# A sum of two input quarters made by accumulating loads

## What was changed

A21's quarter is loaded straight to S1's place by the main queue. GpSimd then issues, for each of the four steps, a load of A22 from HBM that adds to what stands there. The plain load of A22 stays, for PG. A21 is loaded once more, four times 512 KB, behind the weights of steps 12 to 15, for S3. VectorE's four additions for S1 go.

```diff
+        s1_begun = [sem(f"s1_begun{j}") for j in range(STEPS)]
+        s1_summed = [sem(f"s1_summed{j}") for j in range(STEPS)]
...
-            return sum(m // STEPS in (PC, PE_, PD, PF) for m in range(n + 1))
+            return sum(m // STEPS in (PE_, PD, PF) for m in range(n + 1))
...
+            def load_s1(j):
+                kh, bh = X_HALVES[A21]
+                k = kh * 8 + 2 * j
+                sp.dma_start(sig_part(j), xT[k:k + 2, :, bh * NB:(bh + 1) * NB].rearrange("a p n -> p a n")
+                             ).then_inc(s1_begun[j], 16)
...
                 if 2 <= n < 2 + 2 * STEPS:
-                    load_x((A21, A22)[n % 2], (n - 2) // 2)
+                    if n % 2 == 0:
+                        load_s1((n - 2) // 2)
+                    else:
+                        load_x(A22, (n - 3) // 2)
+                if 0 <= n - 12 < STEPS:
+                    load_x(A21, n - 12)
...
+        @block.gpsimd
+        def _(gp):
+
+            for j in range(STEPS):
+                kh, bh = X_HALVES[A22]
+                k = kh * 8 + 2 * j
+                gp.wait_ge(s1_begun[j], 16)
+                gp.dma_start(sig_part(j), xT[k:k + 2, :, bh * NB:(bh + 1) * NB].rearrange("a p n -> p a n"),
+                             accum_op=ALU.add).then_inc(s1_summed[j], 16)
...
-                if i in (PC, PE_, PD, PF):
+                if i == PC:
+                    eng.wait_ge(s1_summed[j], 16)
+                elif i in (PE_, PD, PF):
                     eng.wait_ge(x_combined, x_combinings(n))
...
-                if i == PC:
-                    dve.wait_ge(x_loaded[A21][j], 16)
-                    dve.wait_ge(x_loaded[A22][j], 16)
-                    nc.vector.tensor_tensor(sig_part(j), x_part(A21, j), x_part(A22, j), ALU.add
-                                            ).then_inc(x_combined, 1)
                 if i == PE_:
...
+                    dve.wait_ge(s1_summed[j], 16)
...
                 if i == PF:
+                    dve.wait_ge(x_loaded[A21][j], 16)
```

## The program it belongs to

```python
sum_emb = sae_features @ emb                       # 1024x2048 @ 2048x512
sum_sq = sae_features * sae_features @ (emb * emb)
interaction = 0.5 * (sum_emb * sum_emb - sum_sq)
h = relu(interaction @ mlp1_w.T + mlp1_b)
interaction_out = h @ mlp2_w.T + mlp2_b
linear_out = sae_features @ linear_w.T + linear_b
return linear_out + interaction_out                # 1024x512, float32
```

## Baseline

| | before |
|---|---|
| time, median of 3 runs | 298.39 us (297.9 to 300.49) |
| time of the profiled execution | 298.69 us |
| its span | 296.9 us |
| TensorE (PE) busy | 288.0 us, 97% |
| VectorE (DVE) busy | 166.0 us, 56% |
| ScalarE (ACT) busy | 136.5 us, 46% |
| GpSimd (POOL) busy | 0.2 us |
| DMA, whole span | 44.26 MB, mean 149 GB/s |
| granted TensorE clock | 1.00 |

### One profiled run, no edit

One profiled execution on the slowest core, in us unless ns is written; L12 is line 12 of the kernel. 1 busy time (PEld: TensorE's weight loads), 2 busy tenths in 40 slices (PEclk: granted clock), 3 DMA queues, 4 the chain that ended last, 5 costly groups with the idle time before them and its releaser, 6 DMA issues.

```text
span 296.9 us, 3222 instructions
## 1 busy us (share of the span) xinstructions
PE 288.0 (97%) x1267; PEld 235.6 (79%) x1267; DVE 166.0 (56%) x172; ACT 136.5 (46%) x167; POOL 0.2 (0%) x4
## 2 busy tenths in 40 slices
PE   6799999799999999999999999999999999999996
PEld 2588888588888888888888888888888888888885
DVE  2656369999757689977643242545332439322332
ACT  2536542445454442542565854947646414544000
POOL 0000000000000000000000000000000000000000
PEclk9999999999999999999999999999999999999999
DMA  6999988342322675229466354353420000000222
GB/s 214 373 373 372 365 295 245 100 140 72 121 94 81 200 210 182 79 99 301 196 250 245 108 180 137 120 181 125 138 76 1 0 0 2 1 0 0 79 100 106
DMA packets 31103, 44.26 MB, mean 149 GB/s; under 512 B 2288, under 2 KB 20976, under 8 KB 31088
## 3 DMA queue, kind: packets, MB, share of 16 engines
q1 hardware_dynamic: 30512, 43.53, 43.5%
q10 hardware_dynamic: 576, 0.52, 0.6%
HBM read 41.95 MB, written 2.10 MB: 148 GB/s over the span
## 4 chain that ended last, share of the span: by engine, by line
PE 81%; DMA 10%; DVE 3%; SPq 3%; issue 1%; ACT 1%; DVEq 0%; ACTq 0%
PE psum L258 66%; PE psum L341 15%; DMA w_raw<-linT 10%; SPq L210 2%; DVE sta_lo L503 2%; DVE sig L469 1%; ACT sta_hi L377 1%; DVE mov_lo L506 0%; SPq L198 0%; SPq L216 0%; DVE s L520 0%; DVE lin L587 0%; SPq L225 0%; DVE tau L498 0%; DVEq L518 0%
## 5 line engine op out<-in xcount | busy, mean ns | idle before, releaser
L258 PE MATMUL psum<-mov_hi,sta_hi 128*128 128x512 f32 x352 | 136.8, 391 | 4.8 <-DVE s L520 1.9
L258 PE MATMUL psum<-mov_hi,sta_lo 128*128 128x512 f32 x352 | 136.1, 389 | 0.0
L258 PE MATMUL psum<-mov_lo,sta_hi 128*128 128x512 f32 x352 | 136.0, 389 | 0.0
L258 PEld LDWEIGHTS psum<-mov_hi,sta_hi 128*128 128x128 f32 x352 | 66.0, 188 | 20.7 <-issue 2.5
L258 PEld LDWEIGHTS psum<-mov_hi,sta_lo 128*128 128x128 f32 x352 | 66.0, 188 | 14.2 <-DVE sta_lo L529 0.4
L258 PEld LDWEIGHTS psum<-mov_lo,sta_hi 128*128 128x128 f32 x352 | 66.1, 188 | 13.7
L546 DVE TENSOR_TENSOR sta_lo<-sig,sta_hi 128x512 fp32r<-128x512 f32 x16 | 11.1, 693 | 54.0 <-ACT sta_hi L419 54.0
L377 ACT CAST sta_hi<-w_raw 128x1024 fp32r<-128x1024 f32 x19 | 20.0, 1053 | 46.0 <-PE psum L258 38.1
L503 DVE TENSOR_TENSOR sta_lo<-w_raw,sta_hi 128x1024 fp32r<-128x1024 f32 x19 | 23.3, 1224 | 23.0 <-ACT sta_hi L377 23.0
L414 ACT ACTIVATE mov_hi<-x 128x1024 fp32r<-128x1024 f32 x16 | 17.0, 1060 | 30.8 <-PE psum L258 30.8
L506 DVE TENSOR_TENSOR mov_lo<-x,mov_hi 128x1024 fp32r<-128x1024 f32 x19 | 23.1, 1217 | 0.0
(11 more groups left out here) (49 smaller groups left out, 203.9 us busy)
## 6 DMA issues: line engine op xcount, KB each, us to landing
x<-xT SPq DMA_DIRECT2D x31, 512.0 KB, 7.0
w_raw<-emb SPq DMA_DIRECT2D x35, 256.0 KB, 2.9
w_raw<-linT SPq DMA_DIRECT2D x35, 256.0 KB, 4.4
sig<-emb SPq DMA_DIRECT2D x16, 256.0 KB, 3.4
outT<-lin SPq DMA_DIRECT2D x7, 256.0 KB, 2.0
w_raw<-w1T SPq DMA_DIRECT2D x1, 1024.0 KB, 5.3
w_raw<-w2T SPq DMA_DIRECT2D x1, 1024.0 KB, 7.5
x<-xT SPq DMA_DIRECT2D x2, 256.0 KB, 3.9
```

The lines of the kernel that those rows point to most:

```text
L258: return nc.tensor.matmul(psum[:, bank, :], sta[:, st, d * P:(d + 1) * P], mov[:, mt, :], start=start, stop=stop, skip_group_check=skip)
```

## Measured

The edit cost 3.0% of the run time.

The changed kernel takes 308.07 us (median of 4 runs, 307.82 to 309.15) against 298.48 us for the kernel before on the same chip. It is slower by 9.6 us. The ratio, reckoned over the single runs, is 1.0301, 95% interval 1.0263 to 1.0338; the quotient of the two medians, 1.032, lies inside it. The profiled execution took 308.14 us, its span is 306.3 us where the span before was 296.9 us.

A forecast was written before the change was run, and what follows sets the result against it. TensorE was taken to bound the kernel; step 10's weights landing 4.5 us later, less 1.1 us for S1's addition, delays the eviction and TensorE by 3.4 us, giving 301.8 us, range 297.3 to 306.5.

The forecast's parts named there:

- the links of the chain: Accumulating loads delay step 8's and step 10's weights, these delay VectorE's eviction of PB's bank by 3.4 us, and TensorE with it.
- the price of the accumulating bytes: On the full DMA engines, accumulating loads reckoned at 373 GB/s: 1.57 MB takes 4.2 us ahead of step 8's weights.
- Taking the additions for S1 from VectorE: On VectorE ahead of PB's eviction, S1's addition goes: about 1.1 of TensorE's 1.9 us wait could come back.
- its lower bound of 297.3 us: Strongest opposite case: accumulations yield to the other queue's backlog, weights land as before, only the 1.1 us gain is left.
- Three of the four accumulations: Ahead of the landing of step 8's weights: 1.57 MB at 373 GB/s, 4.2 us.
- a dearer byte: On the DMA engines: if an accumulating byte costs more than a plain one, the loss is larger, skewing the range; unsized.
- The fourth accumulation: Ahead of the landing of step 10's weights: adds 0.52 MB, 1.4 us.
- 4.5 and 3.4: Step 10's weights, landing at 48.85 us before, move by 4.5 us; the eviction and TensorE's restart by 3.4 us.
- A21's later reload: Later reloads of A21 fall into a thinner DMA stretch and cost nothing.

## Review

### Why the prediction was wrong

The kernel took 308.07 us where 301.8 was forecast in a range of 297.3 to 306.5. The direction was right and so were the links of the chain. Two sizes failed: the price of the accumulating bytes, which was taken as plain, and the clock after the longer stand, which the sum did not contain.

The main cause of the slowdown is the second load of A22 into a stretch in which the DMA engines are already full, made dearer by its addition. It delays the weights of steps 8 and 10, these delay VectorE's eviction of product PB's banks, and TensorE starts step 8, the first of product PC, at 62.19 us and not at 54.25. Three kernels show the shares: with GpSimd's four loads left out, the kernel took 296.16 us; with the loads made but nothing added, 303.66 us; with the addition, 308.07 us. So the bytes cost 303.66 - 296.16 = 7.5 us and the addition 308.07 - 303.66 = 4.4 us, each with what the clock takes after the stand that it makes. The spans of the profiled executions give 8.1 and 4.0 us. The first two kernels were timed in one set and the third in another, in which the unchanged kernel took 299.68 and 298.48 us, so the shares are good to about 1 us. A second pair points the same way: with the plain loads of A22 put off until later, so that the first 50 us carry no more bytes than with no second load, the kernel took 300.54 us, 4.4 us more than without. That the figure is 4.4 again is partly chance, as this kernel's executions lie between 298.87 and 301.93 us and its delay arose one step later.

Point by point:

- Taking the additions for S1 from VectorE was to give back 1.1 us of a stand of 1.9 us. The mechanism holds, the size was too small: with nothing in place of the additions, the whole stand went, and the span fell from 296.9 to 294.2 us. The forecast's own sum takes an addition off twice, ahead of the release of step 10's load and ahead of the eviction, and in the changed kernel each gave back 1.14 us; its lower bound of 297.3 us counted only one of them. Some of the 2.7 us lies in the first 15 us, where that kernel and the changed one stood less than the profiled execution before; why is open.
- Three of the four accumulations were to land ahead of step 8's weights and delay them by 4.2 us, reckoned at the plain rate of 373 GB/s. The price is the step that failed. The third moved its bytes from 42 to 46 us, just ahead of the weights' landing at 46.53 us, so the count was right, but the delay was 7.08 us. With the addition left out, the weights landed at 43.55 us, 4.10 us later than before: the forecast for plain bytes was right, and the addition is what it lacked. It had named a dearer byte as the risk of its range, without a size; the engines spent 1.8 times as long on one.
- The fourth accumulation was to add 1.4 us to step 10's load. That load measured 3.14 us more from release to landing. With plain loads, step 10's weights landed at 53.29 us, 4.44 us later than before, and step 8 started 3.30 us later; the forecast had 4.5 and 3.4.
- The clock was not in the sum. Before the change, TensorE stood 1.9 us and went on at a granted clock of 1.00 in the profiled execution (over whole executions of that kernel the mean lay between 0.988 and 1.00); after the 4.5 us stand of the changed kernel it went on at 0.50, 1.2 GHz, and lost 1.46 us by the end. With 18 products of zeros put on TensorE through most of that stand, the clock stayed at 1.00 and the kernel took 306.64 us, 1.4 us less. The clock counts for plain bytes too: with nothing added, step 8 started where the forecast had it, but the clock behind the stand took 2.1 us, and so the kernel took 303.66 us and not 301.8. The page "TensorE: Matmul & The Clock Gate" of the Trainium skill, Part 1, gives just these two levels, half clock when idle and full clock when busy. The rows of 0.50 and 1.00 agree.
- That A21's later reload would be free held: it is part of the kernel without GpSimd's loads, which took 296.16 us.

Put together for the changed kernel: step 8 starts 7.94 us later, 3.30 of it from the plain bytes, less what VectorE gave back, and 4.64 from the addition (57.55 us without it, 62.19 with it). With 1.46 us of clock behind it that makes 9.4 us, the difference of the two spans.

How an accumulating load comes to cost 1.8 times a plain one was not taken apart. The page "DMA: Bandwidth & Descriptors" of the Trainium skill says in its rules for kernel authors that "The accumulate reads its destination and writes it later". An extra read of what is there would fit the 1088 packets against 576 and the 180 GB/s against 331, but no run here separates the read from the packets.

### What to carry to other kernels

Work moved from an engine to a DMA is paid in the stretch where the load runs: look at GB/s and the share there, and reckon its bytes, at the accumulating price (here 1.8 times the plain one), into the landing of every load behind it. Here a stand of 4.5 us in place of 1.9 cost TensorE another 1.46 us of clock behind it, so a sum that ended where TensorE restarts came out too small. Follow one chain link by link with its times: TensorE's busy time grew by 4.8 us here, and only 1.4 to 1.5 us of that was the clock on the path.

### What the runs showed of the hardware

- An accumulating load of float32 from HBM into SBUF, issued by GpSimd, ran at 180 GB/s of engine time; the same load without the addition at 331 GB/s, and the main queue at 335 GB/s in the changed kernel.
- While accumulations run, the full engines together fall from some 370 GB/s to between 255 and 272, and the share stays at 1.10 or 1.11: here the share didn't tell dear bytes from cheap ones, GB/s did.
- GpSimd's issue of one such load took 1.20 us with the addition and 0.72 us without (medians of 4).
- Products of zeros, 379 ns each, through most of the time in which TensorE had otherwise stood, held the granted clock at 1.00.
